# Attention: rounded copies of the exponentials on GpSimd in every second unit

## The diff under test

ScalarE makes EU in every even unit (before, in blocks 1 to 3, it made three of four in part of the block). GpSimd makes EU in the odd units, where VectorE did it. Because GpSimd also issues the stores of the first layer norm's output and two small transfers, these are placed between its units, and VectorE's reordering copy of the latter comes at unit 50 of the second block instead of 46.

```diff
 def u_on_act(n):
-    if n >= 64 and 10 <= n % 64 < 36:
-        return n % 4 != 3
     return n % 2 == 0

 N_ACT_U = [sum(u_on_act(i) for i in range(n + 1)) for n in range(NU)]
-N_DVE_U = [sum(not u_on_act(i) for i in range(n + 1)) for n in range(NU)]
+N_POOL_U = [sum(not u_on_act(i) for i in range(n + 1)) for n in range(NU)]
...
         def unit(n):
             x = ET[:, n % 4, :]
             e.wait_ge(a_exp, n + 1)
-            if not u_on_act(n):
-                ge(e, pe_pv, n - 2)
-                e.tensor_scalar_mul(EU[:, n % 3, :], x, (AL - 1.0) / AL).then_inc(v_eu)
-                e.wait_ge(v_eu, N_DVE_U[n])
+            if u_on_act(n):
+                e.wait_ge(a_eu, N_ACT_U[n])
             else:
-                e.wait_ge(a_eu, N_ACT_U[n])
+                e.wait_ge(g_eu, N_POOL_U[n])
             e.tensor_sub(EV[:, n % 4, :], x, f(EU[:, n % 3, :])).then_inc(v_ev)
...
-            if qi == 1 and u == 46:
+            if qi == 1 and u == 50:
                 e.wait_ge(s_evt, 16)
                 e.tensor_copy(EVP[:], EVT[:].rearrange("p (a r) -> p r a", r=4)).then_inc(v_evp)
...
-        def store_z1(qi):
-            for t in range(4):
-                e.wait_ge(v_z, 4 * qi + t + 1)
-                r = (qi * 4 + t) * 128
-                e.dma_start(out=z1d[r:r + 128, :], in_=XT[:, t, :]).then_inc(s_zst, 16)
-
-        store_z1(0)
-        e.wait_ge(s_zst, 64)
-        e.wait_ge(pe_bt, 8)
-        e.dma_start(out=EVT[:], in_=z1d[9:16:2, :]).then_inc(s_evt, 16)
-        e.wait_ge(v_evp, 1)
-        e.dma_start(out=evd, in_=EVP[:]).then_inc(s_evd, 16)
-        for qi in range(1, 4):
-            store_z1(qi)
+        def store_z1(qi, t):
+            e.wait_ge(v_z, 4 * qi + t + 1)
+            r = (qi * 4 + t) * 128
+            e.dma_start(out=z1d[r:r + 128, :], in_=XT[:, t, :]).then_inc(s_zst, 16)
+
+        def eu(n):
+            e.wait_ge(a_exp, n + 1)
+            ge(e, pe_pv, n - 2)
+            e.tensor_scalar_mul(EU[:, n % 3, :], ET[:, n % 4, :], (AL - 1.0) / AL).then_inc(g_eu)
+
+        for n in range(NU):
+            qi, u = divmod(n, 64)
+            if not u_on_act(n):
+                eu(n)
+            if qi >= 1 and u in (33, 35, 37, 39):
+                store_z1(qi - 1, (u - 33) // 2)
+            if n == 64 + 43:
+                e.wait_ge(s_zst, 64)
+                e.wait_ge(pe_bt, 8)
+                e.dma_start(out=EVT[:], in_=z1d[9:16:2, :]).then_inc(s_evt, 16)
+            if n == 64 + 55:
+                e.wait_ge(v_evp, 1)
+                e.dma_start(out=evd, in_=EVP[:]).then_inc(s_evd, 16)
+        for t in range(4):
+            store_z1(3, t)
```

More of the change, by code:

```diff
@@ L193, in build_nc @@
                                                           sem("v_nb"))
-    v_eu, v_ev, v_rc, v_u32, v_uq, v_btv, v_r1, v_st, v_z, v_zc = (
-        sem("v_eu"), sem("v_ev"), sem("v_rc"), sem("v_u32"), sem("v_uq"), sem("v_btv"), sem("v_r1"), sem("v_st"),
+    v_ev, v_rc, v_u32, v_uq, v_btv, v_r1, v_st, v_z, v_zc = (
+        sem("v_ev"), sem("v_rc"), sem("v_u32"), sem("v_uq"), sem("v_btv"), sem("v_r1"), sem("v_st"),
         sem("v_z"), sem("v_zc"))
@@ L199, in build_nc @@
         sem("v_s2"), sem("a_n2"))
-    g_c, g_idn = sem("g_c"), sem("g_idn")
+    g_c, g_idn, g_eu = sem("g_c"), sem("g_idn"), sem("g_eu")
     def f(ap):
```

## What the kernel has to compute

```python
q = (x @ Wq.T).reshape(b, t, 8, 256)
kv_latent = x @ Wkv_down.T                       # [b, t, 64]
k = (kv_latent @ Wk_up.T).reshape(b, t, 8, 256)
v = (kv_latent @ Wv_up.T).reshape(b, t, 8, 256)
scores = jnp.einsum('bqhd,bkhd->bhqk', q, k) * 256 ** -0.5
attn = softmax(scores, axis=-1)
out = jnp.einsum('bhqk,bkhd->bqhd', attn, v)
x = layernorm(x + out.reshape(b, t, 2048) @ Wo.T)
x = layernorm(x + ffn(x))
```

## Baseline

| what | value |
|---|---|
| time, median of 2 runs | 1747.28 us (1745.41 to 1749.14) |
| profiled execution: time | 1744.84 us |
| profiled execution: span of its slowest core | 1743.2 us |
| busy in that span: PE / VectorE / ScalarE / GpSimd | 1574.0 / 1223.9 / 838.8 / 58.8 us |
| chain that ended last: PE / DMA / VectorE / ScalarE | 64% / 11% / 10% / 7% |

### Its profile

The page is one execution under the profiler, slowest core; times in us unless marked ns, Lnnn a source line. Parts: engine busy times, 40 slices in busy tenths (PEclk is TensorE's granted clock), DMA queues, the critical chain, the costliest instruction groups (busy, mean ns, idle before and its releaser), DMA issues.

```text
span 1743.2 us, 22346 instructions; the slowest of 8 cores (1719.4 to 1743.2 us)
## 1 busy us (share of the span) xinstructions
PE 1574.0 (90%) x6556; PEld 1214.3 (70%) x6556; DVE 1223.9 (70%) x2039; ACT 838.8 (48%) x1000; POOL 58.8 (3%) x86
## 2 busy tenths in 40 slices
PE   5788799998998988869989999998989989999997
PEld 2456466676665665758768888886768768888885
DVE  0355687998989999776646766775766756676655
ACT  1444687988989988332232233224533213223324
POOL 1000000000000000001100000001101100000000
PEclk9989899999999999989999999999999989999999
DMA  8320232112011013457562223234428643222302
GB/s 228 102 77 10 73 104 69 47 43 88 7 56 61 8 60 118 132 146 159 115 163 83 75 80 105 89 85 138 150 85 192 121 116 102 88 75 80 96 25 97
DMA packets 75076, 163.45 MB, mean 94 GB/s; under 512 B 13096, under 2 KB 29480, under 8 KB 74704
## 3 DMA queue, kind: packets, MB, share of 16 engines
q1 hardware_dynamic: 65552, 128.43, 24.7%
q0 software_dynamic: 9408, 33.59, 8.0%
HBM read 145.06 MB, written 16.92 MB: 93 GB/s over the span
## 4 chain that ended last, share of the span: by engine, by line
PE 64%; DMA 11%; DVE 10%; ACT 7%; issue 7%; SPq 1%; DVEq 0%; ACTq 0%; POOL 0%; POOLq 0%
PE S L640 18%; PE P L670 13%; PE P L672 12%; PE S L527 4%; PE P L545 4%; PE P L547 3%; DMA e1b<-z1d 3%; DVE EV L817 3%; ACT ET L1167 3%; DMA W2R<-w 2%; DMA WQ<-wq 2%; PE P L558 2%; ACT EU L1173 2%; DMA DT<-rcd 1%; PE S L429 1%
## 5 line engine op out<-in xcount | busy, mean ns | idle before, releaser
L640 PE MATMUL S<-ZM,W1M 128*128 128x512 f32 x2048 | 471.8, 391 | 13.2 <-DVE HM L721 5.9
L640 PEld LDWEIGHTS S<-ZM,W1M 128*128 128x128 f32 x2048 | 386.6, 189 | 95.7 <-issue 15.3
L670 PE MATMUL P<-W2M,HM 128*128 128x512 f32 x1024 | 407.6, 398 | 35.3 <-DVE HM L721 35.3
L672 PE MATMUL P<-W2M,HM 128*128 128x512 f32 x1024 | 405.1, 396 | 0.0
L817 DVE TENSOR_TENSOR EV<-ET,EU 128x1024 fp32r<-128x1024 f32 x256 | 307.1, 1220 | 16.4 <-ACT EU L1173 3.9
L1167 ACT ACTIVATE ET<-S,nbias 128x1024 f32<-128x1024 f32 x256 | 282.2, 1112 | 33.0 <-PE S L527 24.2
L1090 ACT ACTIVATE W2M<-W2R 128x512 fp32r<-128x512 f32 x128 | 74.4, 625 | 381.0 <-PE P L672 330.7
L670 PEld LDWEIGHTS P<-W2M,HM 128*128 128x128 f32 x1024 | 197.0, 192 | 79.1 <-issue 37.8
L545 PE MATMUL P<-EU,KVT 128*128 128x512 f32 x512 | 207.7, 406 | 33.6 <-DVE EV L817 32.5
L672 PEld LDWEIGHTS P<-W2M,HM 128*128 128x128 f32 x1024 | 196.9, 192 | 41.1
L547 PE MATMUL P<-EV,KVT 128*128 128x512 f32 x512 | 202.3, 395 | 0.0
(11 more groups left out here) (113 smaller groups left out, 1263.3 us busy)
## 6 DMA issues: line engine op xcount, KB each, us to landing
W1R<-w SPq DMA_DIRECT2D x64, 512.0 KB, 3.6
W2R<-w SPq DMA_DIRECT2D x128, 256.0 KB, 4.3
WQ<-wq SPq DMA_DIRECT2D x16, 512.0 KB, 12.6
XR<-xT SPq DMA_DIRECT2D x16, 512.0 KB, 6.0
WO<-wo SPq DMA_DIRECT2D x16, 512.0 KB, 7.5
XT<-xtok SPq DMA_DIRECT2D x16, 512.0 KB, 6.9
z1d<-XT POOLq DMA_DIRECT2D x16, 512.0 KB, 3.3
E<-evd SPq DMA_DIRECT2D x64, 128.0 KB, 3.5
```

The costliest lines, as they stand in the source:

```text
L640: mm = e.matmul(ps[:, half * 512:(half + 1) * 512], W1M[m % 2][:, k, c, :], ZM[:, half, c, k, :], start=(c == 0 and k == 0), stop=(c == DC ...
L670: e.matmul(ps[:], HM[:, hs, 0, t * 128:(t + 1) * 128], W2M[tau % 2][:, k, 0, :], start=(k == 0), stop=False)
L672: mm = e.matmul(ps[:], HM[:, hs, 1, t * 128:(t + 1) * 128], W2M[tau % 2][:, k, 1, :], start=False, stop=(k == 3))
```

## Measured

The edit cost 7.1% of the run time.

The changed kernel took 1878.68 us (median of 12 runs), the kernel before, run beside it, 1747.69 us. The ratio is 1.0708, 95% interval 1.0677 to 1.0739, slower by 7.1% or about 124 us. The profiled execution of the changed kernel took 1862.08 us, its slowest core spans 1860.2 us.

The account below looks back on a forecast made before the run. VectorE and ScalarE were taken to bound attention. VectorE's 388.9 us, GpSimd's 141 to 205 and half of 56 idle gave 558 to 622 against 520, 38 to 102 more; handoffs pushed upward: 1825 us, range 1760 to 1890.

Parts of the forecast that it names:

- the turns: In attention, GpSimd's multiply and VectorE's two-input subtraction were expected not to run beside each other; no row showed it.
- the sum: Attention's forecast time: VectorE's and GpSimd's work in sequence plus half VectorE's idle time, 558 to 622 us against 520.
- Attention is bounded by VectorE and ScalarE: Attention, 187 to 707 us: VectorE busy 464.0 of 520 us, ScalarE 456.2, the chain of waits running through both.
- The multiply on GpSimd costs 1.1 to 1.6 us: Each of 128 multiplies added on GpSimd in attention, estimated from a memset and a select: 141 to 205 us in all.
- One shared sequence: In attention, VectorE's remaining 388.9 us and GpSimd's 141 to 205 us follow one another: 530 to 594 us before idle time.
- ScalarE is relieved of 20 us: In attention, 18 of ScalarE's 146 second exponentials go, at 1.11 us each.
- The way to the other side: Full overlap in attention hides GpSimd's 205 us; PE's 468 us bounds, attention about 490, total 1717; no separate chance given.

## Looking back

### Why the prediction was right, and where its sum was not

The prediction was 1825 us, 1760 to 1890, slower; measured were 1878.68 us and a ratio of 1.0708, which is 1871 us from the 1747.69 of the kernel before. The direction held, and the turns that the sum rests on exist. But they are the smaller part of the loss. The sum had no term for the larger one, the wait for a long multiply, and its own top was 102 us of loss, 1849 us: the time lies in the range by the margin put on it and by two errors of opposite sign, and that is luck in part.

**The main cause** is the length of GpSimd's multiply in a chain that every pair of units must pass. It takes at least 2.76 us where VectorE took 0.68; VectorE now stands idle 145 us in front of its subtractions waiting for it, and two units take 3.96 us in a plain stretch instead of 3.07. With GpSimd multiplying only 256 of the 1024 columns (at least 0.84 us) the kernel was 0.85% slower than before instead of 7.1%, and attention fell from 635.3 to 529.4 us (before: 516.6). Of these 105.9 us, 40.8 came back when VectorE's subtraction was replaced by an equally long maximum with one SBUF input, which takes no turns with the multiply. The other 65 us, the difference of the two runs, are the multiply's latency, if the two parts add up. The last 13.3 us of the 118.7 are a store that the change placed too late; they came back with the store earlier. 105.9 + 13.3 = 119.2 us, so nothing else of the change, the even split between ScalarE and GpSimd and the extra handoffs included, leaves a trace in the time, net of the work that VectorE and ScalarE are spared.

TensorE's clock has a share in these parts that no run isolates. In attention it stood at 1.2 GHz for 98 us of the changed kernel, 44 us with the maximum, 39 us with the short multiplies and 16 us before. In pairs of units wholly at 2.4 GHz the changed kernel lost 0.60 us for a pair against the kernel before and 0.18 us against the one with the maximum, 76 and 23 us for 128 pairs, by estimate. So the turns with the subtraction cost 23 to 41 us, and latency is the larger part either way.

- **Attention is bounded by VectorE and ScalarE, and the change acts there.** Right as to the place: nearly the whole loss lies in attention (118.7 us); the stages behind it took 1028.0 and 1030.7 us.
- **The multiply on GpSimd costs 1.1 to 1.6 us**, scaled from a memset and a select. This is the mis-sized term: it takes 2.77 us undisturbed, where VectorE took 0.68. With 256, 512 and 1024 columns it took at least 0.84, 1.49 and 2.76 us, about 2.5 ns for each column and 0.2 us fixed. Scaled to 1024 columns the memset gave 0.9 us and the select over 128 columns 1.6 us; neither was a price for a long multiply. The Trainium skill, "GPSIMD Engine Reference", section "4.1 Engine selection", calls elementwise operations with one input roughly line-rate on this engine. Here the multiply took four times VectorE's time.
- **GpSimd's multiply and VectorE's subtraction take turns.** Right, and shown: with the subtraction replaced by the one-input maximum no maximum took over 1.22 us, and the multiply's mean fell from 3048 to 2789 ns. And with 1024-column multiplies on GpSimd that nobody waits for, added to the kernel before, the second and third block took 21 and 24 us longer at an unchanged clock. But the turn was taken to last the whole multiply. The trace shows it for about the first 0.9 us of 2.77; after that the subtraction runs beside it at 1.22 us. The Trainium skill, "SBUF — State Buffer", section "Who interferes with whom", names these pairs: a VectorE instruction with two SBUF inputs against a GpSimd instruction that reads SBUF, and not one with one input in the plain mode. The trace agrees with that. The Trainium skill, "SBUF — State Buffer", section "Summary: rules for kernel authors", has the second of such a pair to issue blocked until the first finishes. Here a multiply that begins in a subtraction does wait for its end (72 end 2.63 to 2.73 us after it), but a subtraction that meets a multiply is free 1.87 us before the multiply's end, and three subtractions that began first were the ones held.
- **One shared sequence, 388.9 us of VectorE and 141 to 205 us of GpSimd, plus half of 56 us idle: 558 to 622 us.** Attention took 635 us, but not as that sum. GpSimd was busy 390 us with the multiplies, 247 of them beside a busy VectorE, and VectorE's idle time grew from 56 to 191 us (644 - 452.5) instead of shrinking to 28. The two errors, a multiply too short and a turn too long, largely cancelled: with the measured 2.77 us the same sum would have given 388.9 + 355 + 28 = 772 us. What set the time was not how full the engines were but what waits for what.
- **ScalarE is relieved of 20 us.** True (146 to 128 second exponentials) and worth nothing: ScalarE now waits 88.7 us for TensorE ahead of its second exponentials.
- **The placement of GpSimd's stores** was not weighed at all: 13.3 us. The diff shows the store behind unit 55; that the reciprocal of unit 52 depends on it through SyncE's queue, where the softmax sums stand behind a load that waits for this store, could have been read from the code.
- **The way to the other side**, full overlap and 1717 us, was 490 us for attention by busy times. It would not have come about without the turns either: with the maximum, which waits for the multiply as the subtraction did, attention still took 594.5 us.

What stays open: how much of the loss is the lower clock's, and which waits would have to go for GpSimd's length to be hidden. A fourth EU buffer took the wait for a ring slot from 88.7 to 8.1 us, but attention only from 635.3 to 627.7 us, because the scores then came late in TensorE's order (59.5 to 114.0 us of waits). Deeper rings with another order of TensorE were not tried, nor short multiplies together with the earlier store.

### What to carry to other kernels

An engine that is idle is not a free engine: if its instruction lies between two others that wait for each other, its length counts and not only its load, so time the instruction on that engine before moving work there. Price it by its own kind: here neither a memset nor a short select told what an elementwise multiply costs. And when a DMA issue moves into another engine's instruction stream, follow what stands behind it in every queue, up to the engine that waits at the end.

### What was not expected of the hardware

- GpSimd's multiply of 1024 float32 columns takes 2.76 us at least, with rounded and with plain output; 512 took 1.49 and 256 took 0.84.
- It holds up VectorE's two-input subtraction only at its beginning: all 65 stretched subtractions of one core can be read as resuming 1.87 to 1.89 us before the multiply's end, three of them although they began first, and 72 multiplies that began in a subtraction ended 2.63 to 2.73 us after it. A one-input maximum of the same length was never held (at most 1.22 us in 256).
- Other VectorE instructions with SBUF inputs were stretched too: the two-input instruction that writes UM, for the finished heads, from 684 to 1075 ns in the mean, the normalisation XT with one SBUF tensor from 807 to 1081 ns, and, beside multiplies that nobody waits for, VectorE's own one-input multiply from 683 to 906 ns. So one input alone did not spare an instruction: those two did 1024 columns in 0.68 and 0.81 us, the maximum that was spared in 1.21. By contrast the addition XT<-P,XT, which reads one PSUM and one SBUF tensor, stayed at 684 (before 689).
